# A 3x3 depthwise filter in a state-space kernel: projected over the halo and filtered with diagonal 64x64 products, normalisation folded into weights

**Trace summary.** The page is one execution under the profiler, slowest core; times in us unless marked ns, Lnnn a source line. Parts: engine busy times, 40 slices in busy tenths (PEclk is TensorE's granted clock), DMA queues, the critical chain, the costliest instruction groups (busy, mean ns, idle before and its releaser), DMA issues. The chain is left out here.

```text
span 1211.9 us, 12930 instructions; the slowest of 8 cores (1201.3 to 1211.9 us)
## 1 busy us (share of the span) xinstructions
PE 958.6 (79%) x3722; PEld 353.1 (29%) x3722; DVE 921.5 (76%) x1272; ACT 706.2 (58%) x1395; POOL 683.8 (56%) x394
## 2 busy tenths in 40 slices
PE   0789798998898898998898875654379499959993
PEld 0223122222222222222222210100067355545541
DVE  4101999989989989989989999998256367625785
ACT  0255775785785785785785684352145335426783
POOL 5002687887887887887787888876411033300222
PEclk9999899999999999999999995775689889879995
DMA  8016889779889789888777678882266892184011
GB/s 215 0 39 158 195 209 203 180 202 211 175 204 202 180 200 210 179 203 197 172 214 201 174 200 201 208 201 55 65 204 157 185 201 106 54 180 79 1 53 52
DMA packets 81990, 191.66 MB, mean 158 GB/s; under 512 B 10496, under 2 KB 42368, under 8 KB 80608
## 3 DMA queue, kind: packets, MB, share of 16 engines
q1 hardware_dynamic: 79120, 176.07, 62.4%
q10 hardware_dynamic: 2800, 14.77, 3.5%
HBM read 155.15 MB, written 35.65 MB: 157 GB/s over the span
## 5 line engine op out<-in xcount | busy, mean ns | idle before, releaser
L818 POOL TENSOR_TENSOR p<-h,c_t 128x1024 f32<-128x1024 f32 x192 | 452.3, 2357 | 149.0 <-DVE h L800 138.9
L800 DVE TENSOR_TENSOR_SCAN h<-da,hst,ps_x 128x512 f32<-128x512 f32 x384 | 468.9, 1263 | 0.0
L643 ACT ACTIVATE da<-dtb,a_neg 128x512 f32<-128x512 f32 x384 | 254.5, 712 | 139.7 <-DVE h L800 95.2
L792 DVE TENSOR_TENSOR ps_x<-ps_x,b_t 128x512 f32<-128x512 f32 x384 | 245.4, 685 | 109.5 <-PE ps_x L423 109.5
L423 PE MATMUL ps_x<-dx_stack,xsel 128*128 128x512 bf16 x384 | 125.6, 411 | 97.3 <-DVE h L800 96.2
L423 PE MATMUL ps_y<-p,ysel 128*32 128x512 f32 x768 | 117.3, 688 | 4.9 <-POOL p L818 4.9
L423 PE MATMUL ps_pp<-early_x 128*128 128x512 f32 x252 | 119.4, 605 | 0.0
L423 PEld LDWEIGHTS ps_x<-dx_stack,xsel 128*128 128x128 bf16 x384 | 25.8, 99 | 247.8 <-DVE h L800 183.3
L1329 POOL TENSOR_TENSOR early_x<-early_x,mix_coef 128x384 f32<-128x384 f32 x33 | 33.0, 999 | 114.1 <-DVE early_x L1305 114.1
L1427 POOL TENSOR_TENSOR b_out<-b_t,b_o 96x512 f32<-96x512 f32 x16 | 20.9, 1308 | 114.1 <-DVE b_o L1568 106.1
L423 PE MATMUL ps_y<-early_x 128*64 128x512 f32 x252 | 61.3, 617 | 12.4 <-ACT early_x L758 12.4
(11 more groups left out here) (188 smaller groups left out, 1557.6 us busy)
## 6 DMA issues: line engine op xcount, KB each, us to landing
dtb<-dt_rows SPq DMA_DIRECT2D x192, 512.0 KB, 7.6
dx_rows<-dx_parts SPq DMA_DIRECT2D x24, 384.0 KB, 3.9
dx_stack<-dx_rows SPq DMA_DIRECT2D x72, 128.0 KB, 4.2
dt_rows<-dt SPq DMA_DIRECT2D x96, 64.0 KB, 6.6
b_at<-spectrum SPq DMA_DIRECT2D x6, 768.0 KB, 18.9
b_dd<-spectrum_back SPq DMA_DIRECT2D x12, 384.0 KB, 11.8
dft_fwd<-in_dft ACTq DMA_DIRECT2D x1, 4224.0 KB, 20.3
b_t<-bc_rows SPq DMA_DIRECT2D x8, 512.0 KB, 8.4
```

What stands on the lines that cost most here:

```text
L643: ins = nc.scalar.activation(da[:, sv % NDA, j, :], dtb[:, sv % NDT, j, :], ACT.Exp, scale=a_neg[:, 2 * sv + j:2 * sv + j + 1])
L792: nc.vector.tensor_tensor(bu[:, j, :], bu[:, j, :], b_t[:, par, b, :], ALU.mult)\
L800: ins = nc.vector.tensor_tensor_scan(h[:, s % NH, j, :], decay[:, j, :], bu[:, j, :], hst[:, 2 * s + j:2 * s + j + 1], ALU.mult, ALU.add)
L818: return nc.gpsimd.tensor_tensor(out, a, b, op)
```

**Timings so far.**

- time, median of 3 runs: 1247.95 us (1203.41 to 1250.84)
- profiled execution, its own time: 1213.74 us
- span of its slowest core: 1211.9 us (cores 1201.3 to 1211.9)
- PE / DVE / ACT / POOL busy: 958.6 / 921.5 / 706.2 / 683.8 us
- VectorE's first multiply of the scan: 118.10 us
- granted TensorE clock, mean of the core: 0.907

**Computes.**

```python
# layer 0, the part in which the change lies; B=16, C=96, H=W=64, DI=192
xn = groupnorm(x, 32 groups)                          # (x - mean) / sqrt(var + 1e-5), no affine
xz = einsum('bhwc,ec->bhwe', xn, in_proj_w)           # 96 -> 2*192
x_in, x_gate = split(xz)
xc = depthwise_conv3x3(x_in, conv2d_w, padding SAME)  # per channel, 9 taps
x_act = silu(xc)                                      # tokens of the scan
ym = mamba(x_act)       # in-proj, conv1d(3), silu, x-proj, softplus dt, scan over 4096 tokens, 16 states
out = einsum('bhwd,cd->bhwc', ym * silu(x_gate), out_proj_w)
x = x + out
# layer 1: token mixing by a DFT over the 4096 tokens, then a quantised MLP (not touched)
```

**Change tried.**

- The input projection is done once per run, over the halo window (660 columns for each image, in two halves), into PSUM; ScalarE copies it into `xi` in SBUF (three copies a run: tiles 2, 0, 1).
- The filter is then nine diagonal products for each tile, 64x64, fp32; the two halves of a tile, and two tiles (or two halves of the columns of tile 2), use different quarters of the array. Tiles 0 and 1 are filtered tap by tap together. Tile 2's result is copied out in three pieces.
- The normalisation's scale is multiplied into the projection weights (`w_in`), its shift is a 97th weight row against a 97th row of the image window that is 1 inside and 0 in the padding. ScalarE's in-place normalisation and the coefficient tables are gone. The gate products use the same weights.
- The setup multiplies no taps and builds no diagonals: both come from memory ready-made (`taps`, `cdiag`). Loads that the filter does not need are waited for only at run -1, step 1. Two small products make the shift row.
- The filter's parts stand at other steps: 14 to 22 in place of 13 to 23, in the lead-in run -1 at 1 to 14 in place of 8 to 16. The three tiles' SiLU all stand at step 23, and in run -1 the residue split of tile 0 stands at step 12.

```diff
@@ setup, SyncE / GpSimd / VectorE / TensorE / ScalarE
-                for k in range(2):
-                    sp.dma_start(xin[0:C, k, :, :], xin_v[0, k]).then_inc(xin_in[k], 16)
+                sp.dma_start(xin[0:C + 1, 0, :, :], xin_v[0, 0]).then_inc(xin_in[0], 16)
+                sp.dma_start(taps[:, :, :, :].rearrange("p n t c -> p (n t c)"), w["taps"]).then_inc(taps_in, 16)
...
-                for t in range(9):
-                    nc.gpsimd.tensor_tensor(taps[0:C, t, :], taps[0:C, t, :], win[:, :], ALU.mult)
...
-                            nc.vector.tensor_scalar(cdiag[at, n, k, :], ident[at, at], cols[at, n, k:k + 1], None, ALU.mult)
+                nc.vector.tensor_copy(shift[:, :, C], nb).then_inc(V.sem, 1)
+                dve.wait_ge(s_w, 4 * 16)
+                for b in range(B):
+                    nc.vector.tensor_scalar(w_in[0:C, b, :, :].rearrange("c h m -> c (h m)"), w_raw, rs[:, b:b + 1], None,
+                                            ALU.mult)
...
+                for b in range(B):
+                    nc.tensor.matmul(ps_x[0:C + 1, 0, b, 0:2 * DI], shift[:, b, :], w_raw, start=True, stop=True)\
+                      .then_inc(shifted, 1)
...
+                    nc.scalar.activation(w_in[C:C + 1, b, :, :].rearrange("c h m -> c (h m)"),
+                                         ps_x[C:C + 1, 0, b, 0:2 * DI], ACT.Copy)
@@ scan stage, TensorE
-                CONV_FROM = 13
-                CONV_AT = [0, 2, 5, 8, 11, 14, 16, 18, 20, 22, 24, 27]
-                LEAD_IN_FROM = 8
-                LEAD_IN_AT = [0, 3, 6, 9, 12, 15, 18, 21, 24, 27]
-                def conv_product(r, par, n):
...
-                    if tile < 2:
-                        ins = mm(banks[tile], taps[:, tap, 0:128], window(tile), tap == 0, tap == 8)
-                    else:
-                        for b in range(2):
-                            ins = mm(banks[2][64 * b:64 * b + 64], taps[:, tap, 128:DI], window(b), tap == 0, tap == 8)
+                CONV_FROM = 14
+                CONV_AT = [0, 1, 2, 7, 11, 12, 14, 17, 19, 21]
+                LEAD_IN_FROM = 1
+                LEAD_IN_AT = [0, 1, 2, 2, 3, 5, 7, 8, 10, 11, 12, 14, 16, 19, 21]
+                def in_proj(c, par, n):
...
+                        before = {2: (c - 1, "xi1"), 0: (c, "xi2"), 1: (c, "xi0")}[n]
+                        wait_step(pe, XI, *before)
+                    if n == 1 and c > 1:
+                        wait_step(pe, AX, c, "raw2")
+                    for hf in range(2):
+                        at = slice(hf * HALO // 2, (hf + 1) * HALO // 2)
+                        for to, b, ch in {0: ((0, 0, 0),), 1: ((0, 1, 64), (64, 1, 0)), 2: ((0, 0, 128), (64, 1, 128))}[n]:
+                            size = 128 if n == 0 else 64
+                            ins = mm(out[to:to + size, hf, 0:HALO // 2], w_in[0:C + 1, b, 0, ch:ch + size],
+                                     xin[0:C + 1, par, b, at], True, True)
+                    ins.then_inc(PI.sem, 1)
+                def conv_part(r, par, n):
...
+                        for swap in range(2):
+                            for half in range(2):
+                                rows, to = 64 * half, 64 * (half ^ swap)
+                                ins = mm(banks[2 + swap][to:to + 64, swap * TC // 2:(swap + 1) * TC // 2],
+                                         taps[rows:rows + 64, 2, tap, :],
+                                         src[rows:rows + 64, swap * ROWS // 2:(swap + 1) * ROWS // 2, :],
+                                         tap == 0, tap == 8)
...
+                    for tile in range(2):
+                        src = window(1 - tile, tap // 3, tap % 3, slice(0, ROWS))
+                        for half in range(2):
+                            rows, to = 64 * half, 64 * (half ^ tile)
+                            ins = mm(banks[tile][to:to + 64], taps[rows:rows + 64, tile, tap, :], src[rows:rows + 64],
+                                     tap == 0, tap == 8)
@@ scan stage, ScalarE
+                LEAD_IN_SPLIT_AT = {12: ("hi0", "hi1", "mid0"), 15: ("hi2",), 17: ("mid1",), 19: ("mid2",)}
                 RAW_AT = 18
+                COPY_AT = {14: ("xi2",), 15: ("xi0",), 18: ("xi1",)}
+                LEAD_IN_COPY_AT = {1: ("xi2",), 2: ("xi0",), 10: ("xi1",), 12: ("raw2",)}
...
-                                    ins = nc.scalar.activation(at, at, ACT.Identity, bias=coefcol[:, b, part, 1:2],
-                                                               scale=coefcol[:, b, part, 0:1])
...
+                                nc.scalar.activation(xi[:, int(tile == 0), :].rearrange("p (h n) -> p h n", h=2),
+                                                     in_proj_banks(r + 2, tile)[:, :, 0:HALO // 2], ACT.Copy).then_inc(XI.sem, 1)
```

More of the change, by code:

```diff
@@ L67, with scan_stage @@
 NPART = 3
-def scan_stage(nc, x, xn, coef, w, dt_rows, dx_rows, bc_rows, delta, early_x, early_delta, early_in):
+def scan_stage(nc, x, xn, w, dt_rows, dx_rows, bc_rows, delta, early_x, early_delta, early_in):
     with ExitStack() as ctx:
@@ L83, in sem @@
             return ctx.enter_context(nc.semaphore(name))
-        taps = early_x[:, 0:9 * DI].rearrange("p (t c) -> p t c", t=9)
+        taps = early_x[:, 0:27 * 64].rearrange("p (n t c) -> p n t c", n=3, t=9)
         xin = early_x[:, 9 * DI:].rearrange("p (k b n) -> p k b n", k=2, b=2)
         xa, dx = (early_delta[:, n * 3 * TC:(n + 1) * 3 * TC].rearrange("p (t n) -> p t n", t=3) for n in range(2))
-        wgate = sb("wgate", [128, DI])
+        xi = early_delta[:, 9 * TC - 2 * HALO:].rearrange("p (i n) -> p i n", i=2)
+        w_in = sb("w_in", [128, 2, 2, DI])
         wm = sb("wm", [128, 2, 2 * DI])
@@ L115, in scan_stage @@
         keepcol = sb("keepcol", [128, 2, 1])
-        coefcol = sb("coefcol", [C, 2, 3, 2])
         xh = sb("xh", [128, 3, TC + 2])
-        win, ident, xsel_f32 = xa[0:C, 0, 0:DI], xa[:, 1, 0:128], xa[:, 2, 0:TC]
+        w_raw, xsel_f32 = xa[0:C, 0, 0:2 * DI], xa[:, 2, 0:TC]
+        shift = dx[0:C, 0, 0:2 * (C + 1)].rearrange("p (b m) -> p b m", b=2)
         xp = sb("xp", [128, TC])
@@ L127, in scan_stage @@
         p = sb("p", [128, NPR, 2, TC])
-        ot = sb("ot", [C, 2, TC])
+        ot = early_delta[0:C, 7 * TC:9 * TC].rearrange("p (b n) -> p b n", b=2)
         ps_x = ctx.enter_context(nc.psum_tensor("ps_x", [128, 2, 2, TC], F32))
@@ L153, in scan_stage @@
         zeroed, taps_in = sem("zeroed"), sem("taps_in")
-        V = Steps(sem("gn_dve"), "gm dev sq vv nb")
+        V = Steps(sem("gn_dve"), "gm dev sq vv nb shift")
+        shifted, s_late = sem("shifted"), sem("late_weights_in")
         with nc.Block() as block:
@@ L165, in _ @@
                 sp.dma_start(gmat, w["group_mean"]).then_inc(gn_const, 16)
[L166 to L170 removed]
+                sp.dma_start(xin[0:C + 1, 0, :, :], xin_v[0, 0]).then_inc(xin_in[0], 16)
+                sp.dma_start(taps[:, :, :, :].rearrange("p n t c -> p (n t c)"), w["taps"]).then_inc(taps_in, 16)
+                todo = [(wm, "wm"), (wswap, "wswap"), (cols, "cols"), (cdiag, "cdiag"), (keep, "keep"), (xpw, "xpw"),
+                        (dtw, "dtw"), (wmo, "wmo"), (wout, "wout"), (ysel, "ysel")]
                 for tile, name in todo:
@@ L173, in _ @@
                     flat = tile[:] if len(tile.shape) == 2 else tile[:].rearrange(f"p {dims} -> p ({dims})")
-                    sp.dma_start(flat, w[name]).then_inc(s_w, 16)
-                sp.wait_ge(s_w, 13 * 16)
+                    sp.dma_start(flat, w[name]).then_inc(s_late, 16)
+                    if name == "wswap":
+                        sp.dma_start(xin[0:C + 1, 1, :, :], xin_v[0, 1]).then_inc(xin_in[1], 16)
             @block.gpsimd
@@ L180, in _ @@
                 nc.gpsimd.memset(hst[:, :], 0.0)
+                nc.gpsimd.memset(shift, 0.0).then_inc(zeroed, 1)
                 nc.gpsimd.memset(dx_stack[:, :, :, :], 0.0)
[L182 to L190, removed]
-                for t in range(9):
-                    nc.gpsimd.tensor_tensor(taps[0:C, t, :], taps[0:C, t, :], win[:, :], ALU.mult)
+                nc.gpsimd.memset(xh[:, :, :], 0.0)
             @block.vector
@@ L217, in _ @@
                 wait_step(dve, V, 0, "nb")
[L218 to L231, removed]
-                            nc.vector.tensor_scalar(cdiag[at, n, k, :], ident[at, at], cols[at, n, k:k + 1], None, ALU.mult)
+                dve.wait_ge(zeroed, 1)
+                nc.vector.tensor_copy(shift[:, :, C], nb).then_inc(V.sem, 1)
[3 more added lines that the diff above has]
+                                            ALU.mult)
                 nc.vector.tensor_copy(xsel[:, :, :].rearrange("p g m -> p (g m)"), xsel_f32)
@@ L242, in _ @@
                 nc.tensor.matmul(ps_y[0:C, 1, 0:B], gmat, vv, start=True, stop=True).then_inc(summed_gn, 1)
+                wait_step(pe, V, 0, "shift")
+                pe.wait_ge(s_w, 4 * 16)
+                for b in range(B):
```

(159 more changed lines are left out.)

10 lines of the change are left out of this document (removed).

**After the run.** The kernel now needs 8.9% more time.

| | before | after |
|---|---|---|
| time, median of all runs | 1226.59 us (1203.41 to 1250.84) | 1312.23 us (1310.16 to 1375.43) |
| ratio of undisturbed runs | | 1.089, 95% interval 1.0859 to 1.0922 |
| span of the profiled execution, slowest core | 1211.9 us | 1308.4 us |
| PE / DVE / ACT / POOL busy | 958.6 / 921.5 / 706.2 / 683.8 us | 921.3 / 920.1 / 701.3 / 675.8 us |
| VectorE's first multiply of the scan | 118.10 us | 130.85 us |

What follows compares the result with a forecast made beforehand. VectorE was taken to set the pace once the scan runs, with the lead-in exposed. Gains of 15, 14 and 6 us sum to 35, from an undisturbed 1207 to 1172 us, range 1150 to 1215.

Steps and rivals of the forecast that it cites:

- The way to slower: In each of six runs TensorE stalls 7 us on ScalarE's new copies ahead of a broadcast; about 1235 us; slower: 0.04.
- First filter pass: Lead-in: begins near 30, products 15 us in place of 25.4, about 2 us exposed, end about 47.5; 15 us gained.
- their terms: First filter pass: three 660-column in-projections at 1.1 us each, nine half-length product sets at 0.43 us each, 3.9 us.
- Second filter pass: Lead-in, before the first broadcast: in-projections and third tile fill gaps, 2.84 us of normalisation gone; about 14 us gained.
- Steady runs: Six filtering runs: half of VectorE's 4.6 us broadcast waits lies in the filter's steps; 6 us back, copy waits deducted.

**Why the prediction was wrong.**

The prediction was 1172 us (1150 to 1215), faster with 0.82. Measured were 1312.23 us, 1.089 times the time before (1.0859 to 1.0922).

**Main cause: each image load got a 97th row, and with it ran on one of the 16 DMA engines.** In the trace of the changed kernel the DMA share falls to 0.06 and the rate to 25 GB/s behind a load; a load in the scan has at most two packets in flight and takes 24.7 to 26.0 us, against 17 to 21 packets and 2.8 to 4.6 us before. SyncE, which issues the transfers, cannot get the next one out for 12 to 23 us. With each image load split into 96 rows and one row, and nothing else changed, the kernel took 1177.21 us. With 97 rows in six loads of the old kernel, and nothing else changed, that took 1311.86 us in place of 1207.32; with 98 rows it took 1206.41. The Trainium skill, page "DMA: Bandwidth & Descriptors", section "Why a DMA increments its semaphore by 16 and not by 1", gives the rule that fits: the engine count is the largest number up to 16 that divides the slowest dimension of both sides, and 97 is prime. That it is the divisor and not the odd number is not shown by these runs alone, as no other odd count was run.

**The step that failed was one that was left out.** The prediction priced products, copies and waits, and took every transfer as unchanged: "it can begin near 30, as neither diagonals nor image normalisation stand ahead". The change widened the image loads from 96 to 97 rows, and the sum had no term for it. In the setup two such loads held SyncE, and by it the end of the setup, to 61 us; TensorE's first filter products began at 61.28, and at 27.78 with the loads split. In the scan six held up the broadcast rows of dt, the step sizes on which every decay depends; VectorE then waited 90.4 us behind ScalarE, which forms the decays, and 0.8 us with the loads split. Of the 133 us between the spans with whole and with split loads, 34.7 lie ahead of VectorE's first multiply and 98.6 after it.

**The way to slower was named with the wrong mechanism.** It was said that TensorE might stall on ScalarE's copies ahead of a broadcast, 7 us in each of six runs. With the loads split, VectorE's waits for TensorE over the scan are 19.9 us in 21 waits, against about 25 (109.5 less the first 84.3) in 32 before: no such stall shows.

**First filter pass: right in its end once the loads are split, in part by luck.** Forecast was a start near 30 and an end at about 47.5 in place of 62.6, with 15 us of products and 2 us exposed for copies. With split loads it began at 27.78 and its last products ended at 48.20 (40.24 + 7.96), 14.4 us earlier than before. Four 64x64 products do run together, as forecast: 7.96 us for 36 logical products of 512 columns, 0.88 per four. But the pass took 20.4 us, not 17: the in-projections and tile 2's products ahead of them took longer than their terms, and the start 2 us early made up for most of it. Eight in-projection instructions that took 2.47 us at 27.78 took 1.33 at 38.09, at a granted clock of 1.00 both times; why the first are slower stays open.

**Second filter pass: mis-sized, 14 us forecast, 7.5 measured.** From the end of the first pass to VectorE's first multiply were 55.47 us before (118.10 - 62.63) and 47.93 with split loads (96.13 - 48.20). TensorE's filter products were no longer the last thing waited for: TensorE idled 5.40 us ahead of the first broadcast, waiting for the parts of dt*x to go out to memory and come back. Issuing that load ahead of another tile's store gained nothing (1178.47 us): it waits for its own store, ten microseconds in flight. Why the store takes that long was not tested.

**Steady runs: 6 us forecast, 5.3 measured** from the first multiply to the last scan start (722.3 before, 717.0 with split loads). Single executions differ by about 2 us here: the old kernel with 98 rows, no slower than before, took 720.2. The tensor work removed (958.6 to 913.1 us busy) was hardly on the path, as said.

The sum of the forecast was 35 us; the three terms measured 14.4, 7.5 and 5.3, 27 together. By its ratio of 0.9759 the kernel with split loads gained 29 us of 1207.32; the unsplit loads cost 135 us on top.

**What to carry to other kernels.**

Read every transfer that a change reshapes as closely as the products. A bias row folded into a 96-row tile adds no product, but it makes the row count of the load 97. Look at the divisors of the count, and bring the extra row with a transfer of its own (1177.21 us here) or pad to a count that divides well (98 rows cost the old kernel nothing).
A wait put down to ScalarE or TensorE may begin two steps earlier: go from the waiting engine to the load it lacks, and from there to what its queue issued just before. A DMA share of about one sixteenth, 0.06 here, is the sign to look for.

**What the runs showed of the hardware that was not expected.**

- A 97-row load of 512,160 bytes moved at 25 to 26 GB/s with a DMA share of 0.06 while nothing else moved, at most two packets in flight, and took 24.2 to 26.0 us in the scan; with 96 rows it took 2.8 to 4.6 us and with 98 rows 3.2 to 4.5, with 16 to 21 packets in flight.
- Such a load holds up what is issued behind it: SyncE was held for 15.76 us issuing one 512 KB broadcast load, and 21.61 us issuing 9 KB, and the broadcast load landed 32.6 us after its issue, 1.7 us after the image load had ended.
- The tensor clock falls in the stall: TensorE was idle from 358 to 370 us in the kernel after, and the granted clock was 1.00 from 354 to 358, 0.74 from 358 to 362 and 0.50, its lower level of 1.2 GHz, from 362 on. A low clock alone is no sign of the stall: it was 0.54 from 346 to 350, with VectorE busy throughout, after TensorE had been busy 0.82 of the 4 us before; and the old kernel with 98 rows, which has no such stall, had 0.65 from 302 to 306 after 1.73 of 4 us.
